# The residual's x loaded by its own DMA, the x statistics split by graph, and an earlier rounding of the next features

**Profiler page.** How to read it: one execution, slowest core, us unless ns; L and a number is a source line. 1 busy time by engine, 2 the same in 40 slices (tenths; PEclk the granted TensorE clock), 3 DMA queues, 4 the chain that set the end, 5 groups by cost and what they waited for, 6 DMA issues and landing times. The chain is left out here.

```text
span 1833.1 us, 37793 instructions
## 1 busy us (share of the span) xinstructions
PE 1760.7 (96%) x11840; PEld 1714.5 (94%) x11840; DVE 1460.2 (80%) x3843; ACT 1074.9 (59%) x2222; POOL 841.6 (46%) x1023
## 2 busy tenths in 40 slices
PE   7999999999999999999899999999999999999996
PEld 6999999999999999999799999999999999999996
DVE  6888888888888888888677777777777777777775
ACT  5565555565555565556556556656565665656664
POOL 4655566655566655566723332333333233322333
PEclk9999999999999999999899999999999999999998
DMA  5100111000111000112111101111011110111100
GB/s 177 34 22 29 40 40 37 24 30 29 40 40 37 24 31 29 40 40 76 54 33 41 39 10 31 40 40 40 9 40 31 40 40 13 35 31 40 40 18 18
DMA packets 55991, 68.79 MB, mean 38 GB/s; under 512 B 3616, under 2 KB 54304, under 8 KB 55968
## 3 DMA queue, kind: packets, MB, share of 16 engines
q1 hardware_dynamic: 55968, 68.51, 11.7%
HBM read 43.33 MB, written 25.17 MB: 37 GB/s over the span
## 5 line engine op out<-in xcount | busy, mean ns | idle before, releaser
L534 POOL TENSOR_TENSOR n_proj_lo<-n_proj,n_proj_hi 128x384 fp32r<-128x384 f32 x256 | 261.0, 1022 | 118.1 <-ACT n_proj_hi L451 117.4
L67 PE MATMUL n_ps_w<-n_w_hi,hT_halves 128*128 128x384 f32 x1152 | 271.8, 344 | 1.1 <-ACT n_ident_r L517 1.1
L72 PE MATMUL n_ps_w<-n_w_hi,hT_halves 128*128 128x384 f32 x1152 | 262.8, 335 | 0.0
L77 PE MATMUL n_ps_w<-n_w_lo,hT_halves 128*128 128x384 f32 x1152 | 262.7, 335 | 0.0
L451 ACT ACTIVATE n_proj_hi<-n_proj 128x384 fp32r<-128x384 f32 x256 | 132.9, 519 | 169.5 <-DVE n_proj L711 169.5
L1182 POOL TENSOR_TENSOR n_c_sigma<-n_c_var,n_half 128x2 f32<-128x2 f32 x64 | 44.6, 696 | 381.0 <-DVE n_c_var L1293 381.0
L72 PEld LDWEIGHTS n_ps_w<-n_w_hi,hT_halves 128*128 128x128 f32 x1152 | 206.2, 188 | 0.0
L77 PEld LDWEIGHTS n_ps_w<-n_w_lo,hT_halves 128*128 128x128 f32 x1152 | 206.0, 188 | 0.0
L67 PEld LDWEIGHTS n_ps_w<-n_w_hi,hT_halves 128*128 128x128 f32 x1152 | 194.8, 189 | 1.4 <-ACT n_ident_r L517 1.4
L711 DVE TENSOR_TENSOR n_proj<-n_ps_w,row 128x384 f32<-128x384 f32 x256 | 142.1, 555 | 48.6 <-PE n_ps_w L77 47.0
L1096 ACT ACTIVATE n_wh_hi<-n_ps_wh 128x512 fp32r<-128x512 f32 x192 | 113.6, 592 | 91.3 <-PE n_ps_wh L77 91.1
(11 more groups left out here) (148 smaller groups left out, 4999.3 us busy)
## 6 DMA issues: line engine op xcount, KB each, us to landing
x_in<-x SPq DMA_DIRECT2D x64, 384.0 KB, 3.6
x<-x_out SPq DMA_DIRECT2D x32, 384.0 KB, 2.7
out<-x_out SPq DMA_DIRECT2D x32, 384.0 KB, 2.5
adj_in<-adj SPq DMA_DIRECT2D x64, 128.0 KB, 2.9
n_w_raw<-weights SPq DMA_DIRECT2D x9, 576.0 KB, 6.7
row<-rows SPq DMA_DIRECT2D x12, 192.0 KB, 8.8
w_raw<-weights SPq DMA_DIRECT2D x3, 576.0 KB, 8.4
const<-consts SPq DMA_DIRECT2D x1, 320.0 KB, 3.4
```

The costliest lines, as they stand in the source:

```text
L67: pe.matmul(out, a_hi, b_hi, start=(i == 0), stop=False)
L72: pe.matmul(out, a_lo, b_hi, start=False, stop=False)
L77: last = pe.matmul(out, a_hi, b_lo, start=False, stop=(i == len(pairs) - 1))
L534: pool.tensor_tensor(proj_lo[:, b, m], proj[:, b, m], proj_hi[:, b, m].bitcast(F32), ALU.subtract).then_inc(proj_lo_ready, 1)
```

**Old kernel.**

- time, median of 3: 1830.24 us (1830.15 to 1831.19)
- profiled execution: time, span: 1834.91 us, 1833.1 us
- TensorE (PE) busy: 1760.7 us (96%)
- VectorE (DVE) busy: 1460.2 us (80%)
- ScalarE (ACT) busy: 1074.9 us (59%)
- GpSimd (POOL) busy: 841.6 us (46%)
- chain that ended last, share by engine: PE 44%; DVE 4%; issue 1%
- x_in load, 384 KB, 64 of them: 3.6 us from issue to landing, median
- x_res copy on ScalarE, network one / two: 32 of 0.84 us each / 32 of 0.84 us each

**Task.**

```python
def _layernorm(x, axis=-1, eps=1e-05):
    m = jnp.mean(x, axis=axis, keepdims=True)
    v = jnp.var(x, axis=axis, keepdims=True)
    return (x - m) / jnp.sqrt(v + eps)

# one layer of network one
u = jnp.einsum('bid,bjd->bij', h, h) / temper
a = jax.nn.softmax(u, axis=-1)
delta = a * adjacency_matrix
attn = delta / (jnp.sum(delta, axis=-1, keepdims=True) + 1e-10)
hl, hs, hr = h @ wl.T + b_l, h @ ws.T + b_s, h @ wr.T + b_r
ctx = einsum(attn * upper, hl) + diag_a[..., None] * hs + einsum(attn * lower, hr)
o = relu((ctx - mean) / jnp.sqrt(var + LN_EPS) * g + beta)
...
h = jnp.maximum(_layernorm(x, axis=-1), 0.0)
x = x + _L0_gnn_ref(h, adj, ...)
h = jnp.maximum(_layernorm(x, axis=-1), 0.0)
x = x + _L1_gnn_ref(h, adj, ...)
```

**Patch.**

`x_res` is filled by a second DMA from the input (in network two, from network one's output), issued right behind the store of the stream's result; the ScalarE copies and the waits on them go. In network one `x_stats_of` becomes three parts: the statistics of graph 0 stand behind `score_max`, those of graph 1 where all of it stood, the mean behind `attn_diagonal`. Also in network one, `relu_hT` of the next step stands ahead of the last rounded projection and of the rounding of the attention.

```diff
@@ network one, SyncE
+            def load_res(i, s):
+                sp.dma_start(x_res[s][:], x_g[bass.ds(i * STREAMS + s, 1)].rearrange("a p b d -> (a p) b d")
+                             ).then_inc(res_loaded[s], 16)
...
             for s in range(STREAMS):
                 sp.sem_inc(x1_stored[s], 16)
+                load_res(0, s)
...
                 sp.wait_ge(o_ready, a_normed)
-                sp.wait_ge(x_res_ready, a_kept)
                 load_x(it + 1, 0)
                 sp.wait_ge(o_ready, b_normed)
-                sp.wait_ge(x_res_ready, b_kept)
                 load_x(it + 1, 1)
                 sp.wait_ge(delta_done, a_adj_used)
                 load_adj(it + 1, 0)
                 sp.wait_ge(x1_ready, a_summed)
                 store_x1(it, 0)
+                load_res(it + 1, 0)
                 sp.wait_ge(delta_done, b_adj_used)
                 load_adj(it + 1, 1)
                 sp.wait_ge(x1_ready, b_summed)
                 store_x1(it, 1)
+                load_res(it + 1, 1)
@@ network one, ScalarE
-            def keep_x(it, s):
-
-                act.wait_ge(x_loaded[s % STREAMS], loads_until(it, s))
-                act.activation(x_res[s % STREAMS][:], x_in[s % STREAMS][:], ACT.Copy).then_inc(x_res_ready, 1)
...
+                relu_hT(it, k + 1)
                 proj_high(it, k, 1, RIGHT)
                 act.wait_ge(aT_ready, after(it, k, 1, 1))
                 act.activation(aT_hi[:], aT[:], ACT.Copy).then_inc(aT_hi_ready, 1)
-                relu_hT(it, k + 1)
                 if (k + 1) % STEPS >= STREAMS:
                     high_hT(it, k + 1)
...
-                if k == 4:
-                    act.wait_ge(x1_ready, after_group(it, 0, G, G))
-                    keep_x(it, 2)
                 if not last:
                     copy_cross(it, k + 1)
-                if k == 4:
-                    act.wait_ge(x1_ready, after_group(it, 1, G, G))
-                    keep_x(it, 3)
@@ network one, VectorE
-            def x_stats_of(it, s):
+            def x_stats_of(it, s, b):
                 t = s % STREAMS
                 dve.wait_ge(x_loaded[t], loads_until(it, s))
-                for b in range(G):
-                    dve.bn_stats(x_stats[:, b, :], x_in[t][:, b, :]).then_inc(x_stats_done, 1)
+                dve.bn_stats(x_stats[:, b, :], x_in[t][:, b, :]).then_inc(x_stats_done, 1)
+
+            def x_mean_of(it, s):
+                t = s % STREAMS
                 carried_wait(x_stats_done, after_group(it, s, G, G))
...
             def residual(it, k, b):
 
                 s = k % STREAMS
-                dve.wait_ge(x_res_ready, after_group(it, s, 1, 1))
+                dve.wait_ge(res_loaded[s], loads_until(it, s))
...
             def step(it, k):
                 proj_bias(it, k, 0)
                 score_max(it, k)
+                if k in (1, 2):
+                    x_stats_of(it, k + 1, 0)
                 proj_bias(it, k, 1)
                 attention(it, k)
                 proj_bias(it, k, 2)
                 if k in (1, 2):
-                    x_stats_of(it, k + 1)
+                    x_stats_of(it, k + 1, 1)
                 proj_bias(it, k, 3)
                 mask_attn(it, k)
                 attn_diagonal(it, k)
+                if k in (1, 2):
+                    x_mean_of(it, k + 1)
                 attn_low(it, k)
...
@@ network two, SyncE (the two waits on x_res_ready and ScalarE's keep_x go as well)
+            load_res(0, 0)
             sp.wait_ge(last_summed, G)
+            load_res(0, 1)
             sp.dma_start(x_g[x_g.shape[0] - 1], x_out[1][:]).then_inc(shared.x1_stored[1], 16)
...
                 sp.wait_ge(sum_ready, a_summed)
                 store_out(it, 0)
+                load_res(it + 1, 0)
                 sp.wait_ge(sum_ready, b_summed)
                 store_out(it, 1)
+                load_res(it + 1, 1)
```

More of the change, by code:

```diff
@@ L215, in network_one @@
         x_stats_done, x_mv_done, x_var_ready = sem("x_stats_done"), sem("x_mv_done"), sem("x_var_ready")
-        x_rstd_ready, x_shift_ready, x_res_ready = sem("x_rstd_ready"), sem("x_shift_ready"), sem("x_res_ready")
+        x_rstd_ready, x_shift_ready = sem("x_rstd_ready"), sem("x_shift_ready")
+        res_loaded = [sem(f"res_loaded{s}") for s in range(STREAMS)]
         scaled_ready, shifted_done, x1_ready = sem("scaled_ready"), sem("shifted_done"), sem("x1_ready")
@@ L264, in _ @@
                 sp.sem_inc(x1_stored[s], 16)
+                load_res(0, s)
             with sp.Fori(0, iters - 1) as it:
-                a_normed, a_kept, b_normed, b_kept, a_adj_used, a_summed, b_adj_used, b_summed = (
+                a_normed, b_normed, a_adj_used, a_summed, b_adj_used, b_summed = (
                     sp.to_reg(v) for v in (
-                        after(it, 0, 1, 1), after_group(it, 0, 1, 1),
-                        after(it, 1, 1, 1), after_group(it, 1, 1, 1),
+                        after(it, 0, 1, 1), after(it, 1, 1, 1),
                         after(it, 2, G, G), after_group(it, 0, G, G),
@@ L292, in _ @@
                 sp.wait_ge(o_ready, after(last, s, 1, 1))
-                sp.wait_ge(x_res_ready, after_group(last, s, 1, 1))
                 load_x(0, s, x1_g)
@@ L518, in _ @@
             copy_cross(0, 0)
-            keep_x(0, 0)
             step(0, 0, first=True, split=(5,))
-            keep_x(0, 1)
             act.wait_ge(rows_loaded, 16 * (1 + ROWS - 3))
@@ L761, in _ @@
             dve.sem_inc(proj_out, 3)
-            x_stats_of(0, 0)
+            for b in range(G):
+                x_stats_of(0, 0, b)
+            x_mean_of(0, 0)
             x_shift_of(0, 0)
@@ L767, in _ @@
             weights_low(2)
-            x_stats_of(0, 1)
+            for b in range(G):
+                x_stats_of(0, 1, b)
+            x_mean_of(0, 1)
             x_shift_of(0, 1)
@@ L914, in _ @@
             with sp.Fori(0, iters - 1) as it:
-                a_normed, a_kept, a_adj_used, b_normed, b_kept, b_adj_used, a_summed, b_summed = (
+                a_normed, a_adj_used, b_normed, b_adj_used, a_summed, b_summed = (
                     sp.to_reg(v) for v in (
-                        after(it, 0, 1, 1), after_group(it, 0, 1, 1), after_group(it, 0, 2, 2),
-                        after(it, 1, 1, 1), after_group(it, 1, 1, 1), after_group(it, 1, 2, 2),
+                        after(it, 0, 1, 1), after_group(it, 0, 2, 2),
+                        after(it, 1, 1, 1), after_group(it, 1, 2, 2),
                         after_group(it, 0, G, G), after_group(it, 1, G, G)))
                 sp.wait_ge(o_ready, a_normed)
-                sp.wait_ge(x_res_ready, a_kept)
                 load_x(it + 1, 0)
@@ L1131, in step @@
                     linear_high(it, k + 1, 0)
[L1132 to L1137, removed]
             act.sem_inc(o_ready, 2)
@@ L1150, in _ @@
             linear_high(0, 0, 0)
-            keep_x(0, 0)
-            act.wait_ge(last_summed, G)
-            keep_x(0, 1)
             step(0, 0)
```

**Predicted.** TensorE was taken as the bound, busy for 96% of the span. The sum was 1830 us plus 75 for the late x, less 7 given back, plus 5 for the earlier rounding, 1903 us; predicted 1902 us, range 1878 to 1930.

**Effect.** Slower: a run takes 6.0% more time than it did.

The changed kernel takes 1938.22 us (median of 5, 1936.86 to 1943.71) against 1830.24 us: a ratio of 1.0597 (95% interval 1.0586 to 1.0608), 108 us slower. That is outside the forecast range of 1878 to 1930 us.

What follows compares the result with a forecast made beforehand.

Steps and rivals of the forecast that it cites:

- The main cause: VectorE in step 1 of network one: moved statistics stand from 419.45 until x lands at 422.99, bias 4.1 us late.
- The term of the wait: TensorE's attention transposes in network one: 3.8 to 5.4 us later per iteration, 61 to 86 us in 16, 75 likeliest.
- the residual's load ahead of x in the queue: DMA queue in network one: 384 KB at about 280 GB/s delays x by 1.4 us more, less if SyncE's dropped wait helps.
- The count: Network one: the wait for x happened 16 times, once in every iteration, so the new wait was taken 16 times.
- the clock behind the wait: TensorE after the new wait: the forecast has no term for a slower clock or longer matmuls.
- sum of waiting: Whole kernel: 75 us of new wait, less 7 us given back, plus 5 us for the rounding, added to 1830 us.
- given back: TensorE in network one: about 7 us of the present waits for the rounded attention, put down to the same late x, go.
- the earlier rounding of the features: Steps 1 and 2 of network one: three activations delay the attention's rounding by some 0.3 us in 16 steps, 5 us.
- The prize: TensorE's idle time in network one: 7.9 us ahead of the scores and 6.1 us ahead of the context, at most some 14 us.
- the other side: Strongest opposing case: x is loaded early enough and the moved rounding clears the two waits, about 1820 us; faster given 4%.
- The sign of the result: Whole kernel: slower 93%, faster 4%, within 0.2% 3%.
- Network two: Second part of the kernel: stays as it is, no time added or taken.

**Why the prediction was wrong.**

**The main cause, foreseen.** The change put half of the x statistics ahead of a bias and ahead of the attention in VectorE's order, while x is loaded only behind the previous iteration's last store. VectorE's waits for x grew from 14.3 to 78.8 us, and TensorE's transposes of the attention waited behind it. With everything of the change left in, and only x loaded some 15 to 34 us sooner, the ratio to the kernel before fell from 1.0597 to 1.0087: 5.1 of 6.0% hang on the late x. The moved statistics alone, on the kernel before, made it 1.0275, and with them put back alone the changed kernel stood at 1.0238.

**The term of the wait was right.** The forecast was 3.8 to 5.4 us of TensorE's time per iteration. The wait at the transposes was 4.7 us in the step shown (4.9 at most), and 0.6 us more at the next transposes. Its two parts held as well: the residual's load ahead of x in the queue was put at up to 1.4 us, and moved behind x it gave 1.1 us of VectorE's wait and 0.8% of the time. The count was off by one: the forecast took 16 iterations from 16 waits for x, and one of these is the first load of the kernel; there are 15 long waits of TensorE, 69 us in all, within the forecast 61 to 86 us.

**The step that failed: the clock behind the wait was left out.** The forecast added 75 us of waiting to the time as if a wait cost its length and nothing else. Its sum of waiting (75 less 7 given back plus 5 for the rounding, 73 us) came out: TensorE stood for 72.1 us more than before. But its busy time, for the same 11840 matmuls, also grew by 36.7 us, and the forecast had put that at nothing. TensorE's granted clock was 0.50 (1.2 of 2.4 GHz) from 470.8 to about 476.5 us, right behind the 4.7 us wait, and three projection matmuls took 1.31 us and 1.16 us instead of 0.68. Over 14 us around the wait the mean was 0.76 in each of 12 iterations. The lost clock in the stretches from 470.8 to 477 us is 2.2 x 0.5 + 2 x 0.5 + 2 x 0.37 = 2.8 us, or 2.5 us less what TensorE stood for in them; in 15 iterations that is an estimate of 38 us. A second estimate, from TensorE's busy time in stretches of 2 us over the whole span, each weighted by what the granted clock lacked of full, gives 38.6 us lost in the changed kernel and 2.9 us in the one before. The Trainium skill's page "TensorE: Matmul & The Clock Gate", Part 1, says that the slow clock is the default and that activity releases it, at the same two levels. The trace agrees with it: the clock was at the lower level behind the wait and came back while TensorE worked.

**Not every wait lowers the clock.** With the moved statistics alone TensorE's waits at the transposes were 2.3 to 2.8 us, and the mean clock over 14 us was 0.88 in 9 of 13 iterations and 0.76 in 4. With the residual's load of stream 1 moved behind the loads of x they were 3.2 to 3.6 us, and the mean was 0.76 in all 13, as with the 4.7 us of the changed kernel. With the statistics back in their old place TensorE's longest waits were 1.2 to 2.3 us, and the mean was 1.00 in 12 of 13. So the longer waits of these four kernels go with more lost clock, up to a point: from 3.5 to 4.7 us nothing more was lost. These kernels differ in more than the wait; no run varied the wait by itself.

**The parts add up to less than the whole.** The moved statistics alone (2.75%), the earlier rounding alone (1.28%) and the residual's load ahead of x in the queue (0.8%) make 4.8%, and the whole was 6.0%. The kernel with the moved statistics alone and the one with the whole change but the residual's load behind x lie 2.4% apart (1.0275 and 1.0517). Between them VectorE's wait for x is nearly the same (63.4 and 61.6 us), but TensorE's long waits grew from 2.3 to 2.8 to 3.2 to 3.6 us, and the clock fell further. So with a late x the earlier rounding and the residual's DMA together cost 2.4%, nearly twice what the rounding costs alone. Which of the two brings the excess is open: no run took back only one of them with x still late.

**A term mis-sized: the earlier rounding of the features.** It was put at 0.3 us in 16 steps, 5 us. Alone it cost 24 us (ratio 1.0128), and with x loaded early 1.9% (1.0087 with it, 0.9898 without). The forecast looked only at whether TensorE's context waits for the rounded attention, and that wait indeed fell. The cost came through VectorE: in order, it stands ahead of the attention's low part until the high part is there (66.4 us in 64 steps, 26.8 us before), and what is behind it in its order, up to the next step's attention, comes late. With the earlier rounding alone TensorE then waited 17.5 us in 30 places for that attention, half of them in step 0, which the forecast had not counted. Besides, VectorE's residual addition took 923 ns on the mean instead of 683 ns. One that ran beside GpSimd's additions took 1.29 us and one with GpSimd idle 0.53 us in the changed kernel; that the new order puts more of them beside GpSimd is the likely reason, not shown by a run.

**Luck in the sum of waiting.** That 73 us were forecast and 72.1 us measured hides errors that cancel: 15 places instead of 16, a rounding order that costs more than 5 us, and 13 us given back instead of 7 (the waits ahead of the context and of the scores fell from 14.0 to 0.9 us).

**The prize was put too low.** The forecast said that at most some 14 us of waits could be won, and gave 1820 us as the other side. With x early and the old rounding order the kernel took 1811.62 us, 18 us less than the one before beside it. Against the profile of the kernel before, TensorE stood for 12.9 us less and was busy for 10.2 us less with the same matmuls; the forecast counted waits alone. The early load is not part of the change, so how much of the 18 us the change itself brings is open.

**What held.** Network two did not change: its one wait was 20.6 us in 32 places before and after. The sign of the result and where it comes from were forecast; what is missing from 1903 us to 1938 us is about the time of the lower clock (36 us).

**What to carry to other kernels.**

Before an instruction is moved forward on an engine that works in order, look up when its input lands, and move the load first; here the change cost 6.0% as it was and 0.9% with an earlier load, and with the rounding order left alone as well the kernel was 1.0% faster than before. Price a new wait of TensorE above its length: read in the trace whether the granted clock falls behind it, and by how much the matmuls that follow stretch. An operation off the critical path can still hold back an engine that stands for it in order, so follow a reordering through that engine to its next user, not only to its first.

**What the runs showed of the hardware.**

VectorE's masked attention product, with both inputs in SBUF, depends on what GpSimd does at that time. In step 1 of the changed kernel, with GpSimd idle behind the wait for x, one took 0.29 us; the statistics of x, with one input, took 0.55 us right after, beside GpSimd's subtraction:

```profile
470.40 0.29 DVE L690 CUSTOM_DVE_ANT_0 n_delta<-n_prob,adj_in 128x128 f32<-128x128 f32 x1
...
470.91 1.00 POOL L525 TENSOR_TENSOR n_proj_lo<-n_proj,n_proj_hi 128x384 fp32r<-128x384 f32 x1 [5.33 <-ACT n_proj_hi L450]
471.08 0.55 DVE L621 BATCH_NORM_STATS2 n_x_stats<-x_in 128x6 f32<-128x384 f32 x1
```

In step 1 of the kernel before the same two products ran beside GpSimd's subtractions (two of them from 419.91 on, 2.08 us) and took 0.95 and 1.13 us:

```profile
419.91 2.08 POOL L534 TENSOR_TENSOR n_proj_lo<-n_proj,n_proj_hi 128x384 fp32r<-128x384 f32 x2
...
420.12 0.95 DVE L697 CUSTOM_DVE_ANT_0 n_delta<-n_prob,adj_in 128x128 f32<-128x128 f32 x1
...
421.01 1.13 DVE L697 CUSTOM_DVE_ANT_0 n_delta<-n_prob,adj_in 128x128 f32<-128x128 f32 x1
```

So these two products together were some 1.5 us shorter behind the stall. The statistics of x took 0.56 us with GpSimd idle (at 469.26) and 0.55 us beside its subtraction. The Trainium skill's page "VectorE: DVE Perf Modes", in the section "Two Vector instructions with no wait between them", says that a second SBUF read interface is shared with GpSimd and carries the second SBUF input; the two-input product that stretches, and the one-input statistics that don't, agree with it, though no run here took the two engines apart on purpose.
